# First attention with copied heads, fillers at its head and end, and two weight chunks asked for behind the first batch

## The chip, the cores and the metric
One program runs on all 8 cores of one Trainium2 chip, each core with 2 of the 16 batches. The metric is the device time of the slowest core in microseconds. The median of three runs of the kernel before is 400.61 us (400.33 to 402.68).

## What is computed
Four stages over x (16 batches, 128 tokens, 256 channels) and a context of the same shape. For every batch, a 128 x 256 matrix is seen by the first attention as 128 feature rows and 256 positions; its 8 heads have 16 rows each.

```
qh, kh, vh = (t.reshape(B, 8, 16, 256) for t in (layernorm(x), ctx, ctx))
qk = einsum('bhdq,bhdl->bhql', qh, kh) / sqrt(16)
x  = x + gamma * einsum('bhql,bhdl->bhdq', softmax(qk), vh)
x  = x + moe16(layernorm(x))            # 16 experts, top 4, clipped gate
x  = x + cross_attention(layernorm(x), ctx)   # 16 heads, fp8 rounding
h  = x + causal_attention(rmsnorm(x));  x = x + h + moe8(rmsnorm(h))
```

The cross attention (16 heads over x and over the context) and the causal attention (16 heads, 4 key groups) follow the usual forms; the change touches neither. All matrices are f32 in the reference.

## The kernel before
Per core, every stage is a loop of short steps, written once per engine; `ticks` runs the functions of a step with a lag each (a function of lag 3 works in tick t on step t - 3). Semaphores order the engines.

**First attention** (`layer0_attention`), 16 steps, step u is head u % 8 of batch u // 8. DVE makes the query of one head by subtracting the mean and multiplying by a mask that is zero outside the head's 16 rows (L354, f32, 128 x 256, a ring of 4). PE multiplies the masked query with the context over all 128 rows (L430, two f32 matmuls of 256 columns). DVE takes the row minimum of the negated scores (L359), ACT the exponentials with their sums (L404), DVE the reciprocals (L366), the pool scales the probabilities (L314), PE turns them (L440, four transposes), ACT evacuates them (L412), and PE multiplies with the head's values (L452, two f32 matmuls of 256 columns, values as weights in 32 columns). Every fourth step DVE adds gamma times the result to 64 rows of x (L375). Lags on PE: scores 0, transposes 3, values 4.

**Fillers.** `keep_clock` (L106) issues products of zeros, bf16, 128 x 512, nine ahead of the first attention and eight, two and one around the norms of the mixture.

**Weights** (`Weights`). Each weight chunk is kept as two bf16 parts. `load` (L196) asks on the pool's queue for a chunk, cast to bf16 (upper). Then DVE (L201, in the first attention) or ACT (L210) writes the negated copy, and `lower` (L219) adds the f32 chunk to it in a second DMA with accumulation, which leaves the lower part. `load(n)` waits until chunk n - 4 is negated, `fetch(n)` is `lower(n)` and `load(n + 4)`. There are 16 slots. A chunk of the first mixture is 384 KB per part. The order is written by hand: `BEFORE` says how many chunks are negated on DVE in the first attention, `PAUSES` the steps of the first mixture that ask for none, the tables `LOADS`, `LOWERS` and `NEGATES` the chunks for each step later on. Chunks 0 to 15 belong to the first mixture, 16 to 19 to the context's heads, 20 to 35 to the cross attention.

**Start.** SP asks for x of batch 0, two small tensors, the context of batch 0, both of batch 1, and then 15 small tensors; ACT asks for the transposed context. The pool computes the root for batch 0 (L293, L295), waits for x and context of both batches (L297 to L299), and asks for chunks 0 and 1; the next two follow between the value copies.

**Mixture** (`moe`). DVE starts it with statistics of x (L711), the pool makes the roots, DVE the norms, PE transposes them and computes the router's logits (L628). Each of the 16 steps has 24 matmuls into the hidden layer (L646) and 12 out of it (L683), each bf16 and 256 columns, and needs both parts of its chunk. The context's heads are filled beside its last steps and after it (L871), and the cross attention's first projection is the first L1323.

## Time and profile before

| what | us |
|---|---|
| median of three runs | 400.61 |
| profiled execution | 402.19 |
| its span (core 2, the slowest) | 400.4 |
| spans of the 8 cores | 396.0 to 400.4 |
| PE busy, share of the span | 356.9, 89% |
| DVE | 282.9, 71% |
| ACT | 250.3, 63% |
| POOL | 169.5, 42% |
| weights moved by the pool's queue | 43.00 MB |

The profile is of one execution. Busy time of an engine counts its instructions; a busy PE is not PE at its peak, since matmuls are pipelined and their ends modelled. A matmul in f32 leaves two records, one in bf16 one, a transpose of 128 columns one. The granted clock is TensorE's, as a share of 2.4 GHz.

### The profile page before, as it was taken

What the parts mean: (1) busy time and instruction counts of PE and PEld (TensorE: products, weight loads), DVE (VectorE), ACT (ScalarE), POOL (GpSimd) and SP (SyncE); (2) the same over time, 40 slices, a digit from 0 to 9 for tenths busy, and PEclk for the clock granted to TensorE, in tenths of its full rate; (3) what the DMA queues carried; (4) which work ended last, traced back from release to release, by engine and by line L of the source; (5) the groups of instructions that cost most, each with busy time, mean ns of one, the idle gap of its engine ahead of it and who ended that gap; (6) DMA issues with size and microseconds to landing.
All of it is one profiled execution on the core that took longest, in us unless ns stands there. A gap on an engine that the chain in (4) does not pass through costs nothing.

```text
span 400.4 us, 7884 instructions; the slowest of 8 cores (396.0 to 400.4 us)
## 1 busy us (share of the span) xinstructions
PE 356.9 (89%) x2696; PEld 279.6 (70%) x2696; DVE 282.9 (71%) x862; ACT 250.3 (63%) x586; POOL 169.5 (42%) x230
## 2 busy tenths in 40 slices
PE   6899989999998758889999987876889879999996
PEld 3665558888884347778888876444666647888885
DVE  3699668899996666799999999563645546354444
ACT  2665537465556868999999984065867736654331
POOL 3878922232413244765665645264345431310000
PEclk8999989999999887999999999899899998999999
DMA  4999999999996889588586671829999957899000
GB/s 89 124 144 147 144 151 139 153 153 153 151 152 90 124 119 144 72 124 111 74 119 102 94 107 16 128 26 136 152 150 145 134 77 106 116 155 124 2 0 29
DMA packets 20952, 44.81 MB, mean 112 GB/s; under 512 B 4384, under 2 KB 5424, under 8 KB 20912
## 3 DMA queue, kind: packets, MB, share of 16 engines
q0 software_dynamic: 17280, 43.00, 76.6%
q1 hardware_dynamic: 3488, 1.05, 1.5%
q8 instruction: 22, 0.36, 0.4%
q10 hardware_dynamic: 144, 0.26, 0.2%
q14 instruction: 18, 0.15, 0.1%
HBM read 87.03 MB, written 0.26 MB: 218 GB/s over the span
## 4 chain that ended last, share of the span: by engine, by line
PE 33%; issue 21%; DVE 19%; POOL 17%; DMA 5%; ACT 3%; SPq 1%; POOLq 0%; DVEq 0%; ACTq 0%
PE ps L646 14%; PE ps L683 5%; POOL ca_rstd L1256 5%; POOL w_upper L196 4%; DVE ca_nq L1515 4%; POOL w_lower L219 4%; DMA w_upper<-in_e_w 3%; DVE ca_stats L1489 3%; PE ps L1323 2%; DVE ca_y L1554 2%; POOL a_prob L314 2%; PE ps L1382 2%; PE ps L452 2%; PE ps L430 2%; PE ps L1347 1%
## 5 line engine op out<-in xcount | busy, mean ns | idle before, releaser
L646 PE MATMUL ps<-m_XT,w_upper 128*128 128x256 bf16 x512 | 88.3, 278 | 0.2 <-DVE m_XT L737 0.2
L210 ACT ACTIVATE w_lower<-w_upper 128x1536 bf16<-128x1536 bf16 (+2 forms) x52 | 70.1, 1352 | 8.7 <-DMA w_upper<-in_e_w 8.7
L646 PE MATMUL ps<-m_XT,w_lower 128*128 128x256 bf16 x256 | 71.1, 278 | 0.0
L646 PEld LDWEIGHTS ps<-m_XT,w_upper 128*128 128x128 bf16 x512 | 50.9, 100 | 7.8 <-DVE m_XT L737 1.0
L683 PE MATMUL ps<-w_upper,m_hT 128*128 128x256 bf16 x256 | 43.6, 273 | 0.8 <-DVE x L832 0.6
L1323 PE MATMUL ps<-w_upper,ct_xs 128*128 128x256 bf16 (+1 forms) x256 | 36.5, 258 | 3.1 <-DVE ct_xs L1103 2.8
L683 PE MATMUL ps<-w_lower,m_hT 128*128 128x256 bf16 x128 | 34.9, 273 | 0.0
L606 ACT ACTIVATE m_hT<-m_hid 128x512 bf16<-128x512 f32 x32 | 20.0, 626 | 23.7 <-DVE m_hid L798 16.7
L1237 POOL TENSOR_TENSOR ca_prob<-ca_prob,ca_rsum 128x512 f32<-128x512 f32 x16 | 16.8, 1049 | 33.6 <-DVE ca_rsum L1547 33.6
L811 DVE TENSOR_TENSOR m_hT<-m_hid,m_hT 128x512 bf16<-128x512 f32 x32 | 22.0, 687 | 12.7 <-ACT m_hT L606 12.7
L219 POOL DMA_DIRECT2D w_lower<-in_e_w x16 | 14.2, 889 | 38.4 <-ACT w_lower L210 35.4
L1323 PE MATMUL ps<-w_lower,ct_xs 128*128 128x256 bf16 (+1 forms) x128 | 30.0, 258 | 0.0
L1446 ACT ACTIVATE ca_qk<-ps,cs_hw 128x256 f32<-128x256 f32 (+1 forms) x64 | 27.8, 538 | 3.0 <-PE ps L1336 3.0
L1323 PEld LDWEIGHTS ps<-w_upper,ct_xs 128*128 128x128 bf16 x256 | 23.9, 102 | 6.9 <-DVE ct_xs L1103 2.1
L683 PEld LDWEIGHTS ps<-w_upper,m_hT 128*128 128x128 bf16 x256 | 24.9, 98 | 4.6 <-DVE m_hT L811 1.6
L646 PEld LDWEIGHTS ps<-m_XT,w_lower 128*128 128x128 bf16 x256 | 25.5, 100 | 3.5
L219 POOL DMA_DIRECT2D w_lower<-in_b_w x16 | 14.2, 890 | 29.6 <-ACT w_lower L210 28.5
L806 DVE TENSOR_TENSOR m_hid<-ps,m_sig 128x512 f32<-128x512 f32 x16 | 11.1, 691 | 22.2 <-ACT m_sig L598 22.2
L1256 POOL TENSOR_TENSOR ca_rstd<-ca_var,half 128x6 f32<-128x6 f32 x16 | 22.0, 1377 | 10.7 <-DVE ca_var L1507 10.7
L1435 ACT ACTIVATE ca_prob<-ps,ca_nmax 128x128 f32<-128x128 f32 x64 | 22.8, 379 | 5.7 <-DVE ca_nmax L1540 5.7
L1264 POOL TENSOR_TENSOR da_nq<-da_ra,da_rb 128x512 f32<-128x512 f32 (+1 forms) x16 | 14.5, 968 | 23.2 <-DVE da_rb L1531 23.2
L598 ACT ACTIVATE m_sig<-ps 128x512 f32<-128x512 f32 x16 | 9.5, 596 | 23.4 <-PE ps L646 23.1
(230 smaller groups left out, 952.2 us busy)
## 6 DMA issues: line engine op xcount, KB each, us to landing
w_upper<-in_b_w POOLq DMA_DIRECT2D x16, 384.0 KB, 11.1
w_lower<-in_b_w POOLq DMA_DIRECT2D x16, 384.0 KB, 11.1
w_upper<-in_e_w POOLq DMA_DIRECT2D x16, 384.0 KB, 11.0
w_lower<-in_e_w POOLq DMA_DIRECT2D x16, 384.0 KB, 11.8
w_upper<-in_c_w POOLq DMA_DIRECT2D x16, 320.0 KB, 8.5
w_lower<-in_c_w POOLq DMA_DIRECT2D x16, 320.0 KB, 7.2
w_upper<-in_d_w POOLq DMA_DIRECT2D x4, 384.0 KB, 8.1
w_lower<-in_d_w POOLq DMA_DIRECT2D x4, 384.0 KB, 7.8
```

The costliest lines, as they stand in the source:

```text
L196: pool.dma_start(self.parts[0][:, s, cols], self.chunks[n]).then_inc(self.upper_in[r], 16)
L210: act.activation(self.parts[1][:, s, cols], self.parts[0][:, s, cols], ACT.Copy, scale=-1.0).then_inc(self.negated, 1)
L219: pool.dma_start(self.parts[1][:, s, cols], self.chunks[n], accum_op=ALU.add).then_inc(self.lower_in[r], 16)
L606: act.activation(hT[:, s, 0].rearrange("p f t -> p (f t)"), hid[:, s, :], ACT.Copy).then_inc(h_hi, 1)
L646: mm = pe.matmul(GU[:, 2 * (u % 2) + half, blocks(f)], w.part(a, FIRST + u, at, at + P), XT[:, b, ch, :], start=(ch == 0 and (a, b) == PRO ...
L683: mm = pe.matmul(OUT[:, e % 2 * B + t, 0:D], hT[:, u % 2, b, f, t * P:(t + 1) * P], w.part(a, FIRST + u, at, at + D), start=(part == 0 and ...
L811: dve.tensor_tensor(hT[:, s, 1].rearrange("p f t -> p (f t)"), hid[:, s, :], hT[:, s, 0].rearrange("p f t -> p (f t)"), ALU.subtract).then ...
L1237: eng.tensor_tensor(prob[:, p], prob[:, p], rsum[:, p, :, None].to_broadcast([P, 4, P]), ALU.mult).then_inc(p_ok, 1)
L1256: pool.tensor_tensor(rstd[:, p, :], var[:, p, :], k.half[:, 0:NH], ALU.pow).then_inc(rstd_ok, 1)
L1323: mm = pe.matmul(QKV[:, bank, lo * P:hi * P], tokens(which, xpart, ch, b), weights, start=(ch == 0 and (wpart, xpart) == PRODUCTS[0]), sto ...
L1435: ins = act.activation(prob[:, p, h, :], S[:, h * P:(h + 1) * P], ACT.Exp, bias=nmax[:, p, h:h + 1], scale=-1.0, accum_out=sums[:, p, h:h ...
L1446: ins = act.activation(qk[:, p, a:b, :].rearrange("p h d -> p (h d)"), TQ[:, a // 4, a % 4 * P:(a % 4 + b - a) * P], ACT.Identity, bias=hw ...
```

## The change
- **Queries and contexts by copied heads.** Normalised x, and the context times -1/4, are each split in an upper and a lower bf16 part (DVE `query_upper`, `query_lower`, `context_lower`, ACT `context_upper`). A 0/1 matrix `pick`, made once on DVE, lets PE copy the 16 rows of two heads four times each into 128 rows of one bank (`spread_pair`, four bf16 matmuls of 256 columns); the copies hold upper and lower parts so that a product over a head's 64 rows is the sum of all four combinations. DVE copies the bank to bf16 (`stacked`). Scores are then bf16 over 64 rows.
- **Values.** The turned probabilities are the weights, 128 x 128, and the values with a column of ones (17 columns) are streamed: four f32 matmuls a head. The last column is the sum, so ACT sums nothing, and the pool scales nothing. DVE divides once a batch (`divided`), PE turns the result (`turn_out`), DVE adds it to x (`update`, 128 rows).
- **Buffers and lags.** Three banks of scores instead of four, four buffers of probabilities; PE's transposes have lag 2, values lag 3.
- **Fillers.** 12 for 9 at the start, 7 inside the first `spread_pair`, 3 behind it, 2 in each of the ticks 0 and 1, 2 ahead of each of the last two transposes, 4 ahead of the last `turn_out`, 10 for 8 before the mixture.
- **Start and weights.** The context of batch 0 is asked for directly behind x of batch 0. The pool waits for it alone before it asks for chunks 0 and 1; chunks 2 and 3 follow the value copy (one instruction) and the second root. The pool's fetches no longer stand between steps. DVE negates chunk n in step 2n + 4 instead of 2n + 5 by lag; `BEFORE` is 6 for 7, and pauses and the cross attention's tables move one place.

```diff
@@ -79,11 +79,10 @@
         def _(sp):
             for b in range(B):
                 sp.dma_start(self.x[:, b, :], io["x"][:, b, :]).then_inc(self.x_in[b], 16)
+                sp.dma_start(self.ctxn[:, b, :], io["ctx"][:, b, :]).then_inc(self.ctx_in[b], 16)
                 if b == 0:
-                    for n in names[:2]:
-                        sp.dma_start(self.small[n][:], io[n]).then_inc(self.first_in, 16)
-                sp.dma_start(self.ctxn[:, b, :], io["ctx"][:, b, :]).then_inc(self.ctx_in[b], 16)
-            for n in names[2:]:
+                    sp.dma_start(self.small["gamma"][:], io["gamma"]).then_inc(self.first_in, 16)
+            for n in names[1:]:
...
-    BEFORE = 7
-
-    PAUSES = (4, 9, 14)
+    BEFORE = 6
...
+
+    PAUSES = (2, 7, 12)
...
-        "c": {**{u: [28 + u] for u in range(8)}, **{u: [27 + u] for u in range(9, 16)}},
+        "c": {u: [27 + u] for u in range(16)},
...
-        "c": {**{u: [24 + u] for u in range(12)}, 13: [36], 14: [37], 15: [38]},
+        "c": {u: [23 + u] for u in range(16)},
...
-        "c": {**{u: [25 + u] for u in range(11)}, 11: [36], 12: [37], 13: [38], 14: [39], 15: [40]},
+        "c": {0: [24], 1: [25, 26], **{u: [25 + u] for u in range(2, 16)}},
...
         root(0)
-        for b in range(B):
-            pool.wait_ge(x_in[b], 16)
-            pool.wait_ge(ctx_in[b], 16)
+        pool.wait_ge(ctx_in[0], 16)
         w.load(pool, 0)
         w.load(pool, 1)
         pool.wait_ge(k.ctxT_in, 16)
...
+        pool.wait_ge(made, 3)
+        pool.tensor_copy(v[:, :, 0:DQ], k.ctxT[:].rearrange("p c b (h d) -> p (c b h) d", d=DQ)).then_inc(v_ok, 1)
+        root(1)
+        w.load(pool, 2)
+        w.load(pool, 3)
+        for n in range(w.BEFORE - 1):
+            w.fetch(pool, n)
+            if n == 1:
                 pool.wait_ge(k.ctx_hi, 1)
                 pool.tensor_tensor(k.ctx2[:, 1], k.ctxT[:], k.ctx2[:, 0], ALU.subtract).then_inc(k.ctx_lo, 1)
-        later = lambda u: root(u) if u else None
-        ticks(STEPS, [(0, value), (0, later), (2, scale), (0, load), (4, fetch), (2, ctx_lower)])
     @block.vector
     def _(dve):
...
+        dve.memset(pick[:], 0.0).then_inc(picked, 1)
+        dve.wait_ge(picked, 1)
+        dve.wait_ge(k.consts, 1)
+        heads = ident[:].rearrange("p (h r) -> p h r", r=DQ)[:, :, None, :].to_broadcast([P, H, 2, DQ])
+        for part in range(2):
+            for kind, at in ((0, slice(part, COPIES, 2)), (1, slice(2 * part, 2 * part + 2))):
+                ins = dve.tensor_copy(pick[:, kind, part].rearrange("p (h s r) -> p h s r", s=COPIES, r=DQ)[:, :, at, :],
+                                      heads)
+        ins.then_inc(pick_ok, 1)
...
+        def context_lower(b):
+            dve.wait_ge(c_hi, b + 1)
+            dve.scalar_tensor_tensor(out=parts[:, 1, 1, b, :], in0=ctxn[:, b, :], scalar=SCALE,
+                                     in1=parts[:, 1, 0, b, :], op0=ALU.mult, op1=ALU.subtract).then_inc(c_lo, 1)
+
+        def query_upper(b):
+            dve.wait_ge(rstd_ok, b + 1)
+            dve.tensor_scalar(xn[:, b, :], x[:, b, :], mv[:, b, 0:1], rstd[:, b:b + 1],
+                              ALU.subtract, ALU.mult).then_inc(normed, 1)
+            dve.wait_ge(normed, b + 1)
+            dve.tensor_copy(parts[:, 0, 0, b, :], xn[:, b, :]).then_inc(x_hi, 1)
+
+        def query_lower(b):
+            dve.wait_ge(x_hi, b + 1)
+            dve.tensor_tensor(parts[:, 0, 1, b, :], xn[:, b, :], parts[:, 0, 0, b, :], ALU.subtract).then_inc(x_lo, 1)
+
+        def stacked(j):
+            dve.wait_ge(spread, j + 1)
+            if j >= 2:
+                dve.wait_ge(scores_ok, 2 * j - 2)
+            dve.tensor_copy(stack[:, j % 2].rearrange("p k t -> p (k t)"), RS).then_inc(stack_ok, 1)
...
+        def divided(b):
+            dve.wait_ge(pv_ok, H * (b + 1))
+            dve.reciprocal(rsum[:, b, :, None], weighed(b)[:, :, DQ:VC]).then_inc(recip_ok, 1)
+            dve.wait_ge(recip_ok, b + 1)
+            dve.tensor_tensor(att[:, b].rearrange("p c (h d) -> p (c h) d", d=DQ), weighed(b)[:, :, 0:DQ],
+                              rsum[:, b, :, None].to_broadcast([P, DC * H, DQ]), ALU.mult).then_inc(att_ok, 1)
+
+        def update(b):
+            dve.wait_ge(att_turned, b + 1)
+            dve.wait_ge(k.first_in, k.FIRST)
+            dve.scalar_tensor_tensor(out=x[:, b, :], in0=R[:, b, 0:D], scalar=gamma[:, 0:1], in1=x[:, b, :],
+                                     op0=ALU.mult, op1=ALU.add).then_inc(x_ok, 1)
+        measure(0)
+        context_lower(0)
+        query_upper(0)
+        query_lower(0)
+        stacked(0)
+
+        def pairs(u):
+            if u % 2 == 1 and u // 2 + 1 < PAIRS:
+                stacked(u // 2 + 1)
+
+        def others(u):
+            if u == 0:
+                measure(1)
+            elif u == 2:
+                query_upper(1)
+                query_lower(1)
+            elif u == 3:
+                context_lower(1)
+            elif u == STEPS // 2:
                 k.cross.make(dve)
+            elif u == H + 3:
+                divided(0)
+            elif u == H + 5:
+                update(0)
         def negate(u):
-            n = u // 2 - 1
+            n = u // 2 - 2
             if u % 2 == 0 and 0 <= n < w.BEFORE:
                 w.negate_on_vector(dve, n)
-            elif u == STEPS - 1:
-                w.negate_on_vector(dve, w.BEFORE)
-        ticks(STEPS, [(-1, measure), (-1, query), (0, minimum), (1, reciprocal), (1, cross_scales), (3, negate),
-                      (5, update)])
+        ticks(STEPS, [(0, pairs), (0, minimum), (0, others), (0, negate)])
+        w.negate_on_vector(dve, w.BEFORE)
+        divided(1)
+        update(1)
...
+        def context_upper(b):
+            act.wait_ge(ctx_in[b], 16)
+            act.activation(parts[:, 1, 0, b, :], ctxn[:, b, :], ACT.Copy, scale=SCALE).then_inc(c_hi, 1)
...
+        def others(u):
+            if u == 0:
+                context_upper(1)
+            elif u == 1:
                 act.wait_ge(k.ctxT_in, 16)
                 act.activation(k.ctx2[:, 0], k.ctxT[:], ACT.Copy).then_inc(k.ctx_hi, 1)
...
-        ticks(STEPS, [(1, exps), (3, evacuate), (1, ctx_upper)])
+        context_upper(0)
+        ticks(STEPS, [(1, exps), (1, others), (2, evacuate)])
...
-        k.keep_clock(pe, 9)
+        k.keep_clock(pe, 12)
         pe.wait_ge(k.consts, 1)
+        pe.wait_ge(pick_ok, 1)
+        def spread_pair(j):
+
+            b, g = j // GROUPS, j % GROUPS
+            if j:
+                pe.wait_ge(stack_ok, j)
+            for kind, ready in ((1, c_lo), (0, x_lo)):
+                if j == 0 and kind == 0:
+                    k.keep_clock(pe, 7)
+                pe.wait_ge(ready, b + 1)
+                for part in range(2):
+                    mm = pe.matmul(RS[:, kind * D:(kind + 1) * D], pick[:, kind, part, g * P:(g + 1) * P],
+                                   parts[:, kind, part, b, :], start=(part == 0), stop=(part == 1))
+            mm.then_inc(spread, 1)
+
+        def pairs(u):
+            if u % 2 == 0 and u // 2 + 1 < PAIRS:
+                spread_pair(u // 2 + 1)
+            if u < 2:
+                k.keep_clock(pe, 2)
...
+            j, rows = u // 2, slice(u % 2 * ROWS, (u % 2 + 1) * ROWS)
+            pe.wait_ge(stack_ok, j + 1)
+            if u >= LOGITS:
+                pe.wait_ge(exp_ok, u - (LOGITS - 1))
             for c in range(DC):
-                mm = pe.matmul(S[:, u % SLOTS, c * D:(c + 1) * D], qm[:, u % SLOTS, c * P:(c + 1) * P],
-                               ctxn[:, b, :], start=True, stop=True)
+                mm = pe.matmul(S[:, u % LOGITS, c * D:(c + 1) * D], stack[rows, j % 2, 0, c * P:(c + 1) * P],
+                               stack[rows, j % 2, 1, :], start=True, stop=True)
             mm.then_inc(scores_ok, 1)
...
         def turn(u):
-            pe.wait_ge(prob_ok, u + 1)
+            pe.wait_ge(exp_ok, u + 1)
             if u >= 2:
                 pe.wait_ge(evac_ok, u - 1)
+            if u >= STEPS - 2:
+                k.keep_clock(pe, 2, 3 + u % 2)
...
+            if u == 0:
+                pe.wait_ge(v_ok, 1)
+            for qc in range(DC):
+                for lc in range(DC):
+                    mm = pe.matmul(R[:, b, (qc * H + h) * VC:(qc * H + h + 1) * VC],
+                                   probT[:, u % 2, lc, qc * P:(qc + 1) * P], v[:, (lc * B + b) * H + h, :],
+                                   start=(lc == 0), stop=(lc == DC - 1))
             mm.then_inc(pv_ok, 1)
-        ticks(STEPS, [(0, scores), (3, turn), (4, weighted)])
-    return x_ok, 2 * B
+
+        def turn_out(b):
+            pe.wait_ge(att_ok, b + 1)
+            for c in range(DC):
+                mm = pe.transpose(R[:, b, c * P:(c + 1) * P], att[:, b, c, :], ident[:])
+            mm.then_inc(att_turned, 1)
+
+        def others(u):
+            if u == H + 4:
+                turn_out(0)
+        spread_pair(0)
+        k.keep_clock(pe, 3)
+        ticks(STEPS, [(0, scores), (0, others), (2, turn), (3, weighted), (0, pairs)])
+        k.keep_clock(pe, 4)
+        turn_out(1)
+    return x_ok, B
...
-        k.keep_clock(pe, 8)
+        k.keep_clock(pe, 10)
```

## Rows read from the trace of the kernel before

**Rows 1.** Slices of the page, 40 of 10 us each: busy tenths.
```profile
PE   6899989999998758889999987876889879999996
...
DMA  4999999999996889588586671829999957899000
```

**Rows 2.** Chain that ended last, by time: start us, us, what.
```profile
8.10 0.57 issue
...
15.58 0.98 PE ps L452 x4
16.56 1.06 PE ps L430 x4
17.62 0.44 PE ps L440 x4
...
54.79 1.08 PE ps L628 x8
...
66.73 1.31 PE ps L683 x12
```

**Rows 3.** Busy us by engine in stretches, TensorE clock, DMA share, GB/s.
```profile
15.00:45.00 30.00, 29.30 (x145) 18.01 (x143) 26.48 (x51) 19.71 (x65) 24.49 (x35) 1.00 1.03 146
...
8.00:12.00 4.00, 4.00 (x12) 2.83 (x11) 2.98 (x8) 2.04 (x8) 3.24 (x9) 0.60 0.52 35
...
330.00:332.00 2.00, 1.97 (x13) 1.17 (x12) 1.64 (x5) 1.32 (x4) 0.00 (x0) 1.00 1.08 144
```

**Rows 4.** Timeline of TensorE: start us, us, instructions.
```profile
1.20 3.68 PE L106 MATMUL ps<-still 128*128 128x512 bf16 x9 [1.20 <-DVE still L101]
6.90 5.53 PE L430 MATMUL ps<-ctxn,a_qm 128*128 128x256 f32 x16 [2.02 <-DVE a_qm L354]
...
50.44 1.90 PE L106 MATMUL ps<-still 128*128 128x512 bf16 x8
...
115.03 0.38 PE L646 MATMUL ps<-m_XT,w_upper 128*128 128x256 bf16 x2
...
137.84 0.59 PE L1323 MATMUL ps<-w_upper,ct_xs 128*128 128x256 bf16 x2 [1.33 <-DVE ct_xs L1103]
...
330.68 1.06 PE L628 MATMUL ps<-s_e_rw,m_fT 128*128 128x8 f32 x8
331.60 0.38 PE L106 MATMUL ps<-still 128*128 128x512 bf16 x1
```

**Rows 5.** Timeline of DVE: start us, us, instructions.
```profile
46.50 1.88 DVE L201 TENSOR_SCALAR w_lower<-w_upper 128x1536 bf16<-128x1536 bf16 x1 [0.31 <-DMA w_upper<-in_b_w]
50.55 0.49 DVE L375 SCALAR_TENSOR_TENSOR x<-ps,s_gamma,x 64x256 f32<-64x256 f32 x1 [2.17 <-PE ps L452]
51.14 0.43 DVE L711 BATCH_NORM_STATS2 b_stats<-x 128x6 f32<-128x256 f32 x1
```

**Rows 6.** Groups by line and form, 0 to 75 us: count, busy us, mean ns, idle before.
```profile
L354 DVE TENSOR_SCALAR a_qm<-x,a_mv,a_rmask 128x256 f32<-128x256 f32 x16 | 15.2, 957 | 0.1
...
L359 DVE TENSOR_REDUCE a_nmax<-ps 128x2 f32<-128x512 f32 x16 | 11.0, 688 | 6.0 <-PE ps L430 5.9
...
L737 DVE TENSOR_TENSOR m_XT<-m_fT,m_XT 128x256 bf16<-128x256 f32 x2 | 0.8, 422 | 0.0
```

**Rows 7.** Timeline of the pool engine (GpSimd): start us, us, instructions.
```profile
5.47 0.57 POOL L295 TENSOR_TENSOR a_rstd<-a_rstd,half 128x1 f32<-128x1 f32 x1
8.68 1.34 POOL L196 DMA_DIRECT2D w_upper<-in_b_w  x2 [2.64 <-DMA ctxn<-in_ctx]
...
93.56 0.87 POOL L219 DMA_DIRECT2D w_lower<-in_b_w  x1 [2.51 <-ACT w_lower L210]
...
129.80 0.92 POOL L219 DMA_DIRECT2D w_lower<-in_c_w  x1 [0.39 <-ACT w_lower L210]
```

**Rows 8.** DMA requests issued at 93.56 and 129.80: KB, us to landing.
```profile
w_lower<-in_b_w POOLq DMA_DIRECT2D x1, 384.0 KB, 12.8
...
w_lower<-in_c_w POOLq DMA_DIRECT2D x1, 320.0 KB, 8.2
```

More of the change, by code:

```diff
@@ L101, in _, with keep_clock @@
             dve.memset(self.still[:], 0.0).then_inc(self.still_ok, 1)
-    def keep_clock(self, pe, times):
+    def keep_clock(self, pe, times, bank=3):
         for _ in range(times):
-            pe.matmul(self.ps[:, 3, :], self.still[:, 0:P], self.still[:], start=True, stop=True)
+            pe.matmul(self.ps[:, bank, :], self.still[:, 0:P], self.still[:], start=True, stop=True)
     def sem(self, name, scope=None):
@@ L251, in layer0_attention @@
     DQ = P // H
-    PAIR = 2 * DQ
-    SLOTS = 4
-    HALF = P // 2
+    GROUPS = H // 2
+    COPIES = 4
+    ROWS = COPIES * DQ
+    VC = DQ + 1
     STEPS = B * H
-    FIRST = [0] + [b * H - 6 for b in range(1, B)]
+    PAIRS = STEPS // 2
+    LOGITS, PROBS = 3, 4
+    SCALE = -float(DQ) ** -0.5
     sb = lambda n, s, dt=F32: k.sb(scope, f"a_{n}", s, dt)
@@ L360, in minimum @@
                               AX.X, ALU.min).then_inc(min_ok, 1)
-        def reciprocal(u):
-            dve.wait_ge(exp_ok, u + 1)
-            if u >= SLOTS:
-                dve.wait_ge(prob_ok, u - (SLOTS - 1))
-            dve.reciprocal(rsum[:, u % SLOTS, :], sums[:, u % SLOTS, :]).then_inc(recip_ok, 1)
-        def update(u):
-            h, b = u % H, u // H
-            if h % 4 != 3:
-                return
-            dve.wait_ge(pv_ok, u + 1)
-            n = h // 4
-            rows = slice(n * HALF, (n + 1) * HALF)
-            dve.scalar_tensor_tensor(out=x[rows, b, :], in0=R[rows, n, 0:D], scalar=gamma[rows, 0:1],
-                                     in1=x[rows, b, :], op0=ALU.mult, op1=ALU.add).then_inc(x_ok, 1)
```

120 lines of the change are left out of this document (34 added, 86 removed).

## The prediction
> **What bounds the kernel now.** I read the slices of the page first [rows 1]. PE is nearly full, and the first five slices, to some 51 us, are the first attention; the DMA engines are full from the second slice to the twelfth. Then the chain of what ended last, inside that stretch [rows 2]. From 14 to 27 us it never leaves TensorE: values (L452) 0.98, scores (L430) 1.06, transposes (L440) 0.44, over and over. One such round, 0.98 + 1.06 + 0.44 = 2.48 us, is one head of one batch, and there are 16. From 15 to 45 us PE is busy 29.30 of 30.00 us at full clock, DVE 26.48, the pool 24.49, ACT 19.71 [rows 3]: the stage is PE's, and what idles beside it costs nothing. It begins with the first score at 6.90 and ends, for its successor, with the mixture's first statistics at 51.14 [rows 4, 5]. The mixture behind it fills PE and the DMA engines at once (slices 7 to 12 of [rows 1]). So the change has two prices: what it takes off PE before 51 us, and whether the weights can follow an earlier mixture.
>
> **What the change does to PE in the stage.**
> - Scores, 32 matmuls, f32 over 128 rows now. After it they are bf16 over 64 rows and 256 columns. No row shows that; the nearest are bf16 matmuls of 256 columns over 128 rows, 12 in 1.31 us on the chain [rows 2], 0.11 each. From below half of that isn't excluded (the two heads' halves side by side); from above 0.27, half of the f32 one's 0.53. I take 0.11, as the columns are the same: 3.5 us.
> - Transposes, 64, unchanged at 0.44 us a head: 7.0 us.
> - Values: two f32 matmuls a head of 256 streamed columns now. After it four, which load 128 x 128 f32 probabilities as weights and stream 17 columns. Nearest is the router's L628, f32, 128 x 128 weights, 8 columns: its four matmuls (eight records) start at 330.68 and the next form at 331.60, at full clock [rows 3, 4], 0.23 each. Lower bound 0.11, a transpose, which also loads 128 columns of f32; upper bound 0.27, the same four in 1.08 us on the chain at 54.79 [rows 2]. I take 0.23: 64 x 0.23 = 14.7 us, the largest term, and hardly below today's 16 x 0.98 = 15.7.
> - New: spreading head rows, four bf16 matmuls of 256 columns for each of seven further pairs, 28 x 0.11 = 3.1 us; fillers inside the loop, 8 x 0.21 (eight take 1.90 with their end [rows 4]) = 1.7 us.
>
> Sum 30.0 us. To it 0.5 us for the first value group, which waits for minimum, exponentials and evacuation, and 0.1 us a head for handovers, 1.6: 32.1 us, 2.0 a head.
>
> **Where it starts and ends.** The root of batch 0 is ready at 6.04 (5.47 + 0.57 [rows 7]), as now. Normalised values, upper and lower part follow at some 0.4 each (the mixture's subtraction of the same size is 0.42 [rows 6]): 7.3. In PE's order stand 12 fillers at 0.41 (nine take 3.68 now [rows 4]), to 6.1, two matmuls of the context's half, and seven more fillers, 1.5 us at the fast pace, to 7.9; two matmuls to 8.2. The bank's copy to bf16 is priced by the minimum, which reads the same 512 columns in 0.69 [rows 6]: 8.9, first score 9.1, against 6.90. With the seven fillers at 0.41 it is 10.5. Last value matmul: 9.1 + 32.1 = 41.2. Tail: reciprocal 0.2, product 0.5, two transposes with their landing 0.4, update 0.49 (today's, half as many rows [rows 5]), four handovers 0.3: statistics at 43.1 where they stand at 51.14. **The stage gives 8.0 us.**
>
> **What stays hidden.** DVE loses 16 query masks, 15.2 us [rows 6], and the reciprocals. It keeps 16 minima and gains seven copies at 0.67 apiece back to back, 15.4 us; six negations, the cross scales, the second batch's parts and the divisions are 8 us more. 23 us from 8.9 on lie under PE's 32; if DVE lost 9 us it would set the end. The pool loses its 16 normalisations and value copies, ACT its accumulator reads; both had room beside PE already [rows 3], and now only their latency counts, two steps for each. On DVE the negation of chunk 6 stands ahead of the last division and waits for that chunk's upper part. Today it waits for chunk 7's until 46.50 [rows 5]; a pair of transfers, 0.79 MB at 146 GB/s [rows 3], is 5.4 us, so chunk 6's is there at 41.1, less what the queue starts earlier.
>
> **The weight queue.** The first two chunks wait today for both batches and go out at 8.68. After it the pool waits for the first context, which I estimate there at 5.0 (it is asked for next to x, whose statistics the pool's 5.47 already follows), but its root of batch 0 stands ahead and ends at 6.04 [rows 7]; with the 0.57 us of issue that the chain shows at 8.10 [rows 2], 6.6. I give the queue 2.1 us (bounds 0 and 2.6). Chunks 2 and 3 go out behind the value copy and the second root, near 11.5, but 0.79 MB stand before them, so the queue has no hole. Chunk 6 lands at 39.0: ahead of 41.2. In the mixture every landing is 2.1 earlier and every need 8.0 earlier. Tightest is the lower part of chunk 15, issued 93.56, landed 12.8 later at 106.4, while PE begins its step at 115.03 [rows 4, 7, 8]: slack 8.6, then 2.7. ACT's negations of the late chunks move by one or two steps with the pauses and cover themselves. Behind the mixture all chunk numbers stand one place back: the second cross chunk takes the place of the request at 129.80, which landed 8.2 later at 138.0, where the first projection starts at 137.84 [rows 4, 7, 8]. Slack about zero, so I charge 0.4 us (bounds 0 and 1.5). Beyond it the DMA slices have air (5 to 8 tenths) and the last two phases' turns aren't touched; the gain is kept. The two extra fillers ahead of the mixture's transposes, 0.4 us, I take as covered by its statistics and roots, which today begin 0.7 us after the fillers do [rows 4, 5] and hold the transposes back longer; bare they would cost 0.4.
>
> **Sum.** The profiled execution took 402.19 us, its span 400.4. 402.19 - 8.0 + 0.4 = 394.6; the median of the three runs, 400.61, lies 1.6 lower: **393.0 us**.
>
> **Rivals.**
> - *Cheap values, then the weights set the end.* At 0.11 each the values save another 7.7 us on PE, which ends at 33.5. But chunk 6 lands at 39.0, its negation takes 0.5 and the tail 1.8: 41.3, a gain of 9.8, of which 0.5 more is lost on the way through the mixture: 391.7. For it speaks L440, against it L628.
> - *Changing the array's shape costs.* A step goes twice between 64 rows and 128. Today it goes twice between 32 columns and 128 and has 0.33 us beyond bare streaming (2.48 - 0.44 - 16 x 0.107, f32 streaming four times and 0.107 being one pass by the 12 in 1.31 less their handover). If all of that is the price, 0.23 a step comes on top of mine, 3.7 us: 396.7. The two L430 take 1.06 and the two L452 0.98 for the same columns [rows 2], so something is paid at a change. By the Trainium skill (TensorEngine Tiling (Array Packing), Tiling Modes, Key Properties) a change of tiling mode drains the engine; the rows are in line with that and don't prove it.
> - *The weights take it back.* If the queue starts no earlier and a pair takes 5.7 us, not 5.4, chunk 15 is 12 x 0.3 = 3.6 us later, the mixture waits 3 us and the cross attention 1.5: 397.5.
> - *Slower than before.* From 8 to 12 us, behind 2.02 us of idle PE, the granted clock is 0.60 [rows 3, 4], 1.2 GHz for most of it. The new loop has more short waits. A step at half clock costs 1.8 us more; the gain is gone with 4.4 such steps, and with 7 of the 16 the kernel is over 1% slower: eight would give 407. Against it: PE remains the bound and so seldom waits.
>
> **Chances.** Forecast 0.58 (its own range 391 to 395), cheap values 0.14, changes of shape 0.15, weights 0.08, clock 0.05. The range for 8 in 10 reaches down to 389.5 (cheap values with all 2.6 us of the queue and nothing lost behind it, 390.3, less 0.8 for the bank's cast and the divisions, which I priced without rows of their own) and up to 398 (changes of shape with a late start of 1.4 us). About 1% is what a measurement of this kernel can tell from no change, so faster means under 396.6: the first two cases, half of the third, a third of the fourth, 0.82; within 1% 0.12; slower 0.06.
>
> **What the new profile would show.** First score near 9.1; a PE step of 2.0 us; value groups of four in 0.92; no wait for a chunk on DVE before 39 us; the mixture's statistics near 43; PE solid through the mixture; the first cross projection about 7.6 us earlier. Value groups near 0.45 and DVE waiting for chunk 6 show the first rival; steps over 2.2 us with gaps around the scores the second; ACT or PE waiting for weights in the mixture the third; a clock under 0.9 between 15 and 40 us the fourth. The forecast is wrong where DVE sets the stage or the first score comes later than 10.5.

## The result and the profile after

| | before | after |
|---|---|---|
| median of the slowest core, us | 400.47 (398.95 to 402.68, 4 runs) | 415.75 (415.15 to 417.01, 4 runs) |
| ratio | | 1.0399, 95% interval 1.0345 to 1.0452 |
| profiled execution, us | 402.19 | 417.01 |
| its span on the slowest core, us | 400.4 | 415.2 |

The change makes the kernel 4.0% slower, where 1.9% faster was forecast. In some executions one die is slower than the other; here and below these are in the medians and ranges and not in the ratios. The page, of the slowest core, shows the same three rows as [rows 1], with the clock's:

```profile
span 415.2 us, 7991 instructions; the slowest of 8 cores (386.9 to 415.2 us)
...
PE   8999999999999864878999997788697979999996
...
PEclk9755557999999988899999999989899999999999
DMA  6997861899999979768988895457999988799000
```

PE is as full as before, so its row doesn't show where the time went. The DMA row now falls to 1 tenth in the seventh slice, where it was at 9: on core 4 GpSimd asks for no weights from 53 to 69 us, as it waits for the first attention to end. The new thing is the third row: from the third slice to the sixth the granted clock is at 5 tenths. The cores differ, and that is the key to the rest (span, mean granted clock):

```profile
core 2: 388.9 us, clock 0.978
...
core 4: 415.2 us, clock 0.918
core 5: 414.8 us, clock 0.926
...
core 7: 386.9 us, clock 0.978
```

Six cores need 408 to 415 us, two need 387 and 389. Five of the six (0, 1, 3, 4 and 6) lose the clock between 15 and 18 us, core 5 only later. The stretches of core 2, one of the fast ones, and of core 4, the slowest, are the same kind of row as [rows 3] (busy us by engine, then TensorE's clock, DMA share, GB/s):

```profile
core 2: us, PE busy (x) PEld busy (x) DVE busy (x) ACT busy (x) POOL busy (x), PEclk, DMA share, GB/s
...
15.00:20.00 5.00, 5.00 (x44) 4.32 (x43) 3.47 (x6) 3.68 (x9) 1.46 (x2) 1.00 1.02 144
20.00:45.00 25.00, 25.00 (x198) 19.91 (x198) 14.99 (x37) 14.03 (x32) 8.51 (x12) 1.00 1.05 153
...
core 4: us, PE busy (x) PEld busy (x) DVE busy (x) ACT busy (x) POOL busy (x), PEclk, DMA share, GB/s
12.00:15.00 3.00, 2.85 (x24) 2.07 (x21) 2.93 (x7) 3.00 (x8) 0.95 (x2) 1.00 0.75 119
15.00:20.00 5.00, 5.00 (x30) 3.90 (x28) 2.60 (x5) 2.79 (x8) 1.46 (x2) 0.63 0.97 135
20.00:60.00 40.00, 40.00 (x181) 32.53 (x182) 13.80 (x31) 14.47 (x33) 8.34 (x11) 0.50 0.88 119
```

Up to 15 us the two cores are alike. From 20 us on core 4 has the granted clock at 0.50, the 1.2 GHz level, for the rest of the stage, and gets through fewer products in 40 us (181) than core 2, at 2.4 GHz, in 25 (198). What TensorE did on core 4 as the clock fell, in its timeline:

```profile
15.65 1.15 PE L493 MATMUL ps<-a_v,a_probT 128*128 128x17 f32 x8
16.64 1.01 PE L454 MATMUL ps<-a_parts,a_pick 128*128 128x256 bf16 x4
17.59 0.60 PE L470 MATMUL ps<-a_stack 64*128 64x256 bf16 x2
18.12 1.11 PE L482 MATMUL ps<-ident,a_prob 128*128 128x128 f32 x4
19.03 1.73 PE L493 MATMUL ps<-a_v,a_probT 128*128 128x17 f32 x8
20.69 0.60 PE L470 MATMUL ps<-a_stack 64*128 64x256 bf16 x2
```

The engine wasn't idle: the last idle time before the fall is 0.15 us, at 13.84. The value group (L493), 0.96 on core 2, takes 1.15, the next one 1.73; transposes (L482) take 1.11 where core 2 has 0.66, scores (L470) 0.60 where it has 0.39. From the scores at 17.59 to those at 20.69 a head lasts 3.10 us, and one with a spread (L454) 3.95 further on: 3.5 on average, against 1.93 on core 2. It adds up to the stage's end: the mixture's first statistics stand at 66.51 on core 4 and at 43.92 on core 2, 22.6 later, which is about fourteen heads at 1.6. The two spans differ by 26.3.

Core 5 loses its clock in another way. Its timeline, first DVE's line, then TensorE's:

```profile
32.85 0.20 DVE L1087 RECIPROCAL cs_inv<-s_c_in_scale 128x8 f32<-128x8 f32 x1 [9.23 <-DMA s_b_db<-in_b_db]
...
25.47 0.96 PE L493 MATMUL ps<-a_v,a_probT 128*128 128x17 f32 x8
34.78 0.60 PE L470 MATMUL ps<-a_stack 64*128 64x256 bf16 x2 [8.34 <-DVE a_stack L352]
...
36.22 1.72 PE L493 MATMUL ps<-a_v,a_probT 128*128 128x17 f32 x8
```

and its stretch from 40 to 60 us, columns as above:

```profile
40.00:60.00 20.00, 20.00 (x91) 16.74 (x90) 5.87 (x12) 7.24 (x16) 2.85 (x4) 0.50 0.97 134
```

DVE waits 9.23 us for the last small tensor (`s_b_db`) before it makes the cross-attention scales in step 8. It feeds TensorE the next bf16 stack, so TensorE has 8.34 us of gap; behind it the clock is 0.50 and stays there. Two things made that wait. DVE reaches step 8 at 23.6 us, where core 2 of the kernel before reached it at 28.3. And the tensor landed late: the first line is its request on core 2 of the kernel before (KB, us to landing), the second on core 5 of the changed kernel.

```profile
s_b_db<-in_b_db SPq DMA_DIRECT2D x1, 16.0 KB, 13.7
...
s_b_db<-in_b_db SPq DMA_DIRECT2D x1, 16.0 KB, 19.5
```

In the kernel before it landed between 23.0 and 25.9 us on all cores, in the changed kernel between 16.1 and 34.6; on core 5 at 32.8. So 4.7 us of the 9.23 come from reaching the step earlier, and 4.5 would have been waited for even at 28.3. What scatters the landings stays open; with the pool's requests late again (`late_requests` below) they still lie between 16.7 and 28.7.

### The profile page after: what moved, and what is told of

The parts are those of the page before. It is cut to its first block, busy times and chain, and to the rows that moved or that the text cites. A ratio compares the mean times of both kernels' runs of the same rounds, so it can differ in the third digit from the quotient of the medians.

```text
span 415.2 us, 7991 instructions; the slowest of 8 cores (386.9 to 415.2 us)
## 1 busy us (share of the span) xinstructions
PE 374.3 (90%) x2793; PEld 298.9 (72%) x2793; DVE 274.6 (66%) x850; ACT 249.1 (60%) x557; POOL 149.9 (36%) x199
## 4 chain that ended last, share of the span: by engine, by line
PE 43%; DVE 19%; issue 18%; POOL 12%; ACT 4%; DMA 4%; POOLq 0%; DVEq 0%; ACTq 0%
PE ps L702 14%; PE ps L493 6%; PE ps L739 5%; POOL ca_rstd L1312 5%; DVE ca_nq L1571 4%; DMA w_upper<-in_e_w 4%; PE ps L105 3%; PE ps L482 3%; POOL w_lower L218 3%; DVE ca_stats L1545 3%; POOL w_upper L195 3%; PE ps L1379 2%; DVE ca_y L1610 2%; PE ps L1438 2%; PE ps L470 2%
## 5 line engine op out<-in xcount | busy, mean ns | idle before, releaser
L702 PE MATMUL ps<-m_XT,w_upper 128*128 128x256 bf16 x512 | 85.5, 273 | 0.5 <-DVE m_XT L793 0.5
L209 ACT ACTIVATE w_lower<-w_upper 128x1536 bf16<-128x1536 bf16 (+2 forms) x53 | 71.5, 1354 | 10.5 <-DMA w_upper<-in_e_w 10.2
L702 PE MATMUL ps<-m_XT,w_lower 128*128 128x256 bf16 x256 | 69.8, 273 | 0.0
L702 PEld LDWEIGHTS ps<-m_XT,w_upper 128*128 128x128 bf16 x512 | 49.9, 98 | 7.0 <-DVE m_XT L793 1.1
L493 PEld LDWEIGHTS ps<-a_v,a_probT 128*128 128x128 f32 x128 | 27.6, 317 | 0.4 <-ACT a_probT L432 0.4
L432 ACT ACTIVATE a_probT<-ps 128x512 f32<-128x512 f32 x16 | 9.6, 599 | 28.3 <-PE ps L482 28.2
L493 PE MATMUL ps<-a_v,a_probT 128*128 128x17 f32 x128 | 26.4, 348 | 0.2 <-ACT a_probT L432 0.2
L105 PE MATMUL ps<-still 128*128 128x512 bf16 x77 | 25.0, 467 | 1.2 <-DVE still L100 1.2
```

What stands on the lines that cost most here:

```text
L105: pe.matmul(self.ps[:, bank, :], self.still[:, 0:P], self.still[:], start=True, stop=True)
L209: act.activation(self.parts[1][:, s, cols], self.parts[0][:, s, cols], ACT.Copy, scale=-1.0).then_inc(self.negated, 1)
L493: mm = pe.matmul(R[:, b, (qc * H + h) * VC:(qc * H + h + 1) * VC], probT[:, u % 2, lc, qc * P:(qc + 1) * P], v[:, (lc * B + b) * H + h, :] ...
L702: mm = pe.matmul(GU[:, 2 * (u % 2) + half, blocks(f)], w.part(a, FIRST + u, at, at + P), XT[:, b, ch, :], start=(ch == 0 and (a, b) == PRO ...
```

## The experiments

All ran beside the kernel before, in three groups, where it had medians of 403.68, 404.14 and 404.77 us. Ratios are against that of the same group. Clock losses are counted in the profiled execution, from each core's stretches, up to 40 us; a loss in the last microseconds of the stage is named where it matters. Where other executions are counted, it is by the cores' spans, which show that a core lost much time and not where.

**One filler per head** (`fill1`): a 512-column product of zeros ahead of every head's transposes.

```diff
-            if u >= STEPS - 2:
-                k.keep_clock(pe, 2, 3 + u % 2)
+            k.keep_clock(pe, 2 if u >= STEPS - 2 else 1, 3 + u % 2)
```

> The changed kernel with one filler (bf16, 512 columns, 0.21 us at the full clock) ahead of the transposes of each of the first 14 heads; the last two keep their two. Theory A (the clock falls because the new head streams few columns while PE loads 128 x 128 f32 weights): granted clock 1.00 from 15 to 45 us on every core, value groups of eight records in 0.82 us instead of 1.7, slowest core's span 389 to 393, time 391 to 395; the 14 fillers cost at most 3.0 us of it. Theory B (the clock falls by the short waits of PE at the start of the loop, some 0.15 us, and stays down): the waits are as before, so the clock falls on most cores near 17 us all the same, time 415 to 420. Theory C (the chip gives less current to cores whose weight queue starts earlier): also no change, 415 to 420.

Measured: 414.75 us (412.92 to 416.55), ratio 1.028 (1.022 to 1.034). The median hardly moves, but the cores do: six of eight keep the clock and end at 391 to 393 us, none falls near 17 us. Cores 2 and 7 (408.7 and 411.5) fall later. TensorE's timeline on core 2:

```profile
32.32 0.60 PE L470 MATMUL ps<-a_stack 64*128 64x256 bf16 x2 [4.72 <-DVE a_stack L352]
```

and the stretch from 34 to 60 us, of core 2 and then of core 0:

```profile
34.00:60.00 26.00, 26.00 (x115) 20.74 (x114) 7.15 (x14) 8.55 (x19) 4.28 (x6) 0.50 0.82 121
...
34.00:60.00 26.00, 24.66 (x190) 19.39 (x192) 16.27 (x50) 13.84 (x27) 7.42 (x13) 1.00 0.92 139
```

The gap of 4.72 us is once more DVE's wait for the small tensors (5.94 us). The filler keeps the clock, but doesn't bring it back: behind the gap core 2 stays at 0.50 although every head has its filler. So there are two ways to lose the clock, and since the slowest core sets the time, closing one of them gives little: theory A's 391 to 395 us missed, its cores' spans and clock near 17 us didn't.

**Four narrow products per head** (`narrow`): in the filler's place four further instructions a head, each of only 17 columns.

```diff
                 k.keep_clock(pe, 2, 3 + u % 2)
+            else:
+                for _ in range(4):
+                    pe.matmul(ps[:, 3 + u % 2, 0:VC], k.still[:, 0:P], k.still[:, 0:VC], start=True, stop=True)
```

> The same place as in the run with one filler per head, but each filler is four bf16 products of 17 columns, so PE has as much to do in time (0.2 to 0.3 us by its weight loads) and hardly streams more. Theory A (few streamed columns): the clock still falls to 0.50 near 17 us on most cores, time 415 to 425. Theory that PE must only be busy more of the time: the clock stays, time 391 to 396. Theories B and C: falls, 415 to 425.

Measured: 415.06 us (413.68 to 417.42), ratio 1.032 (1.026 to 1.038). In the profiled execution seven cores keep the clock and core 5 falls behind a gap of 9.0 us, so theory A, which had most cores fall near 17 us, missed here. One execution doesn't separate this edit from the filler; `narrow_scales_late` below does.

**Values of 32 columns** (`wide32`): each head's value block is padded from 17 to 32 columns, and nothing else is added.

```diff
-    VC = DQ + 1
+    VC = 2 * DQ
...
-            dve.reciprocal(rsum[:, b, :, None], weighed(b)[:, :, DQ:VC]).then_inc(recip_ok, 1)
+            dve.reciprocal(rsum[:, b, :, None], weighed(b)[:, :, DQ:DQ + 1]).then_inc(recip_ok, 1)
```

> The value matmuls stream 32 columns (16 values and 16 columns of ones) where the change streams 17; nothing else differs. 64 x 15 f32 columns more in each stage, about 0.1 us a head if they show at all, none if the weight loads hide them. Theory A: more streamed columns per head, so fewer cores fall or they fall later; time between 390 and 414. Theories B and C: 415 to 418, as the changed kernel.

Measured: 410.23 us (406.42 to 441.38), ratio 1.015 (1.008 to 1.022). Seven of eight cores keep the clock (387 to 393 us); core 2 falls behind a gap of 4.7 us, again from the wait in step 8. In another of the four executions four cores need 404 to 407 us.

**The requests late again** (`late_requests`): the second part of the change undone in the pool's wait.

```diff
-        pool.wait_ge(ctx_in[0], 16)
+        for b in range(B):
+            pool.wait_ge(x_in[b], 16)
+            pool.wait_ge(ctx_in[b], 16)
```

> The changed kernel with the pool waiting for x and context of both batches again before it asks for the first two chunks. Theory A and B: the clock falls as in the changed kernel, 415 to 417, since at half clock nothing waits for weights in the stage. Theory C (the earlier weight queue takes the clock): clock 1.00 again and 390 to 395. On a core whose clock stays, the wait of DVE for chunk 6 ends about 2 us later than at 40.6.

Measured: 415.34 us (413.69 to 419.67), ratio 1.031 (1.024 to 1.038). Four cores fall near 17 us without a gap and two behind gaps of 3.5 and 4.0 us. The pool's earlier requests aren't the cause. Nor do they bring the weights sooner, as far as the stage shows: DVE's wait for chunk 6, expected to end 2 us later than at 40.6, ends at 39.24 and 38.08 on cores 1 and 7, which keep their clock.

**The scales behind the heads** (`scales_late`): the wait of step 8 is moved to where the small tensors have long landed.

```diff
-            elif u == STEPS // 2:
-                k.cross.make(dve)
...
         ticks(STEPS, [(0, pairs), (0, minimum), (0, others), (0, negate)])
+        k.cross.make(dve)
```

> The changed kernel with one move: the cross attention's scales, for which DVE waits on all small tensors, are made behind the 16 heads instead of in step 8. In the changed kernel that wait holds DVE for 5.9 and 9.2 us on two of eight cores, since the last small tensor lands up to 19.5 us after its request. Theory D (two ways to lose the clock: the wait in step 8 on some cores, and the thin stream of the heads near 17 us on others): no wait for small tensors in the stage and no PE gap of several us on any core, but a good part of the cores still falls to 0.50 near 17 us; time 410 to 416. Theory E (the wait alone is the cause): clock 1.00 on all cores, 387 to 392.

Measured: 417.31 us (416.10 to 421.32, six executions) against 404.14, no interval; 410 to 416 was expected. Three to five cores end over 407 us in each. In the profiled execution no core's stage has a gap left, and still the clock goes on cores 0, 2 and 6, here on core 0:

```profile
15.00:20.00 5.00, 5.00 (x33) 3.88 (x32) 2.94 (x6) 3.10 (x8) 1.46 (x2) 0.70 1.10 131
20.00:45.00 25.00, 25.00 (x115) 20.34 (x115) 9.08 (x16) 9.61 (x23) 6.49 (x9) 0.50 0.92 128
```

The wait alone isn't the cause either: with it gone, the fall at 17 us remains.

**Both at once** (`fill1_scales_late`): the two diffs above, of `fill1` and `scales_late`, together.

```diff
-            if u >= STEPS - 2:
-                k.keep_clock(pe, 2, 3 + u % 2)
+            k.keep_clock(pe, 2 if u >= STEPS - 2 else 1, 3 + u % 2)
...
+        k.cross.make(dve)
```

> One filler a head and the scales behind the heads. With one filler alone no core fell near 17 us, and the two of eight that fell had PE idle for 4.7 and 6.3 us behind DVE's wait in step 8. Theory D: all cores keep 1.00 through the stage, spans 388 to 393, time 391 to 395, faster than the kernel before by 2 to 3%. If a core still falls, it falls without a gap, and theory D's account of the second way is wrong.

Measured: 401.18 us (398.96 to 401.70, six executions), ratio 0.989 with a wide interval (0.971 to 1.008). So it is perhaps 1% faster than the kernel before and not shown to be; the 391 to 395 us of theory D missed. What it said of the clock holds: in the profiled execution all eight cores have 1.00 in every stretch from 15 to 45 us, and in the six executions all 48 cores end between 390 and 400 us.

**Wider values and late scales** (`wide32_scales_late`): the diffs of `wide32` and `scales_late`.

```diff
-    VC = DQ + 1
+    VC = 2 * DQ
...
+        k.cross.make(dve)
```

> Value matmuls of 32 columns and the scales behind the heads, no filler added. Theory D: as with one filler, 390 to 394, if the 15 further columns are enough on all cores; a fall near 17 us on one core in some executions would put the slowest at 405 to 415.

Measured: 399.34 us (397.65 to 429.78, four executions), against 404.14; no interval. In the profiled execution all eight cores have 1.00 from 15 to 45 us. The 390 to 394 us expected missed.

**Narrow products and late scales** (`narrow_scales_late`): the diffs of `narrow` and `scales_late`.

```diff
+                for _ in range(4):
+                    pe.matmul(ps[:, 3 + u % 2, 0:VC], k.still[:, 0:P], k.still[:, 0:VC], start=True, stop=True)
...
+        k.cross.make(dve)
```

> Four narrow products of 17 columns a head and the scales behind the heads. Streamed columns per time fall by this against the changed kernel. If the share of streamed columns decides near 17 us, cores fall there, 405 to 416; if the number of matmuls or the busy time does, none falls, 390 to 395.

Measured: 415.15 us (413.01 to 417.93, six executions), no interval. Core 6 falls near 17 us and cores 0 and 1 lose the clock between 35 and 40. Two stretches of core 6, and one of core 5, which keeps it up to 40 us:

```profile
15.00:20.00 5.00, 5.00 (x37) 3.84 (x37) 2.75 (x5) 2.65 (x7) 1.46 (x2) 0.66 1.01 151
20.00:45.00 25.00, 25.00 (x139) 20.29 (x139) 9.09 (x16) 8.84 (x21) 5.54 (x8) 0.50 0.96 134
...
20.00:45.00 25.00, 25.00 (x227) 20.53 (x227) 13.39 (x32) 14.06 (x32) 8.32 (x11) 0.95 1.05 159
```

More instructions of the same short kind only make the fall rarer (one or two cores end over 407 us per execution instead of three to five); longer products end it, whether added as fillers or as the values' 15 further columns.

**The early requests alone** (`early_only`): in the kernel before, context 0 asked for behind x 0, and the pool waits for it alone.

```diff
+                sp.dma_start(self.ctxn[:, b, :], io["ctx"][:, b, :]).then_inc(self.ctx_in[b], 16)
                 if b == 0:
                     for n in names[:2]:
                         sp.dma_start(self.small[n][:], io[n]).then_inc(self.first_in, 16)
-                sp.dma_start(self.ctxn[:, b, :], io["ctx"][:, b, :]).then_inc(self.ctx_in[b], 16)
...
-        for b in range(B):
-            pool.wait_ge(x_in[b], 16)
-            pool.wait_ge(ctx_in[b], 16)
+        pool.wait_ge(ctx_in[0], 16)
```

> The kernel before with the second part of the change alone: context 0 is requested directly behind x 0, and GpSimd requests weight chunks 0 and 1 once context 0 has landed, without waiting for batch 1. Theory (the earlier requests are harmless, the clock falls through the first attention's own TensorE stream): no core's granted clock falls to 0.50 in the first attention, and as TensorE, not the weights, bounds that stage in the kernel before, the time is that of the kernel before within 0.5% (398 to 402 us). Rival (the earlier requests disturb the stage): cores fall to 0.50 between 15 and 45 us and the time is 408 us or more. Second rival (the two chunks come sooner and the mixture gains): 1 to 2 us faster.

Measured: 403.70 us (402.15 to 405.51, 12 executions), ratio 0.9985 (0.9966 to 1.0003). The granted clock from 12 to 45 us is 1.00 on all eight cores. As the theory says: harmless, and next to worthless while TensorE sets the stage. In the kernel before it is 1.00 on seven; core 1 falls to 0.50 at 14 us, behind a gap of 1.93 us, and is back at 1.00 from 18 us on.

**A wait put into the kernel before** (`before_scales_at4`): its cross scales made behind head 4 instead of 8.

```diff
-            if u == STEPS // 2:
+            if u == 4:
                 k.cross.make(dve)
```

> The kernel before with one edit: VectorE makes the cross-attention scales, for which it waits for all small tensors, behind head 4 instead of behind head 8, so about 10 us earlier, at 18.4 us instead of 28.3; the last small tensor lands at about 25 us. Theory (a wait of VectorE that starves TensorE for some microseconds makes the granted clock fall, and it stays down to the end of the stage): VectorE waits 5 to 8 us, TensorE shows a gap of 4 to 7 us at 20 to 26 us, behind it the clock is 0.50 on many cores, and the time is 412 to 422 us. Rival (a thicker TensorE stream, 1.9 us busy of 2.4 with 256-column matmuls, brings the clock back at once): the gap costs its own length, 404 to 408 us, with the clock at 1.00 again two or three steps behind it. Second rival (the gap is absorbed by the weights' wait later): 400 to 402 us.

Measured: 411.16 us (409.27 to 412.32), ratio 1.016 (1.013 to 1.018), between the ranges of theory (412 to 422) and rival (404 to 408). The timeline of core 0, first DVE's line, then TensorE's:

```profile
24.04 0.20 DVE L1031 RECIPROCAL cs_inv<-s_c_in_scale 128x8 f32<-128x8 f32 x1 [6.16 <-DMA s_b_db<-in_b_db]
...
25.68 2.08 PE L430 MATMUL ps<-ctxn,a_qm 128*128 128x256 f32 x4 [4.71 <-DVE a_qm L354]
...
33.23 1.13 PE L430 MATMUL ps<-ctxn,a_qm 128*128 128x256 f32 x4
...
35.71 1.13 PE L430 MATMUL ps<-ctxn,a_qm 128*128 128x256 f32 x4
```

and its stretches:

```profile
24.00:28.00 4.00, 2.31 (x7) 1.85 (x8) 3.93 (x14) 1.02 (x4) 2.38 (x4) 0.54 0.19 12
28.00:32.00 4.00, 4.00 (x14) 2.14 (x13) 2.76 (x6) 1.51 (x5) 3.30 (x6) 0.60 1.01 147
32.00:45.00 13.00, 13.00 (x65) 8.00 (x64) 12.39 (x19) 8.52 (x27) 10.56 (x16) 1.00 1.05 136
```

The wait of 6.16 us makes a gap of 4.71, and behind it the clock falls, as the theory says; but it is back at 1.00 from 32 us on, some two heads later, and a head lasts 2.48 again (33.23 to 35.71). So the rival's half of the expectation held as well: the old stream, 256-column products, has its clock back within some 8 us, and the gap costs 6.4 us in all (411.16 - 404.77). The changed kernel's stream doesn't get it back before the stage ends, as the stretches of cores 4 and 5 above show, and so a wait costs more there: `fill1`, with waits of 5.94 and 7.49 us, ends at 408.7 and 411.5 us on the cores that waited and at 391 to 393 on the others, 17 to 20 us sooner. Of the smallest gaps here, 3.4 us, one on each of cores 3, 4 and 7, the first two were followed by 0.52 and 0.57 and the third by no fall.

**Fillers in the first half only** (`fill1_first8_scales_late`).

```diff
                 k.keep_clock(pe, 2, 3 + u % 2)
+            elif u < 8:
+                k.keep_clock(pe, 1, 3 + u % 2)
...
+        k.cross.make(dve)
```

> The changed kernel with the cross scales made behind the 16 heads and one filler product ahead of the transposes of heads 0 to 7 only; heads 8 to 13 have none. Theory (the thin stream must be thickened in every step, wherever it is thin the clock can fall): cores fall to 0.50 in the second half of the stage, between 30 and 45 us, 2 to 5 of 8 per run, and the slowest core gives 408 to 416 us. Rival (only the beginning, near 17 us, is exposed; once the clock has held there it holds): no core falls and the time is 398 to 401 us.

Measured: 400.76 us (397.92 to 417.45), ratio 0.990 (0.986 to 0.994). Seven cores of the profiled execution hold 1.00 through 45 us. The eighth, core 5, falls at the very end of the stage (0.79 from 40 to 45 us) and has 1.00 again from 48 us on, behind the ten fillers that stand ahead of the mixture. The theory (a fall in the unfilled half on two to five cores) missed; the rival, that mainly the beginning is exposed, is nearer, with two reserves: core 5's late fall, and the execution of 417.45 us, in which the four cores of die 0 needed 406 to 416 us and of which no trace tells where. Cores 0 and 1 of `narrow_scales_late` fell after 35 us as well. Why the beginning is the more exposed part stays open.

**The best version again** (`wide32_scales_late_b`): the kernel of `wide32_scales_late`, unchanged.

```diff
-    VC = DQ + 1
+    VC = 2 * DQ
...
+        k.cross.make(dve)
```

> The version of the run wide32_scales_late a second time, beside the kernel before on another occasion: values products of 32 columns instead of 17, cross scales behind the 16 heads. Theory (both ways of losing the clock are closed, and what is left of the change is its gain): no core falls in the first attention in any execution, and the time is 1.0 to 1.8% below the kernel before (394 to 398 us where that is 400.5). Rival (the earlier ratio of 0.988 was the kernel before being slow on that occasion): ratio 0.995 to 1.005.

Measured: 399.44 us (397.46 to 400.70) against 404.77, ratio 0.9854 (0.9826 to 0.9882): 1.5% faster than the kernel before, and by the two ratios 5.2% faster than the changed kernel (0.9854 / 1.0399 = 0.948). TensorE's timeline on core 2:

```profile
23.80 0.98 PE L492 MATMUL ps<-a_v,a_probT 128*128 128x32 f32 x8
24.61 0.60 PE L453 MATMUL ps<-a_parts,a_pick 128*128 128x256 bf16 x4
```

and a stretch of it:

```profile
20.00:45.00 25.00, 25.00 (x201) 20.23 (x201) 15.00 (x35) 14.48 (x32) 8.34 (x11) 1.00 1.06 159
```

The wider value group takes 0.98 where the narrow one took 0.96, and its successor starts 0.81 after it (23.80 to 24.61), as it did at 0.82 there (15.49 to 16.31 on core 2, in the rows further down). The 15 further columns cost nothing. As expected, the gain lies between 1.0 and 1.8%; all eight cores of the profiled execution hold 1.00 from 15 to 45 us, and no core in the six ends over 399 us.

## Why the prediction was wrong

The step that failed is the one on the slower rival: "Against it: PE remains the bound and so seldom waits." It took idle time of TensorE as the only thing that lowers the clock, by the one row it had (0.60 behind 2.02 us of idle, [rows 3, 4]). Cores 0 and 4 fell with no idle time over 0.15 us in their rows from 7 us on, inside a stream of short products. And TensorE did wait, 8.34 us on core 5, since a second step was missing: "the cross scales" stand in the sum of what DVE does under PE's 32 us, but not their wait for the small tensors. On core 2 of the kernel before these had landed 2.5 us ahead of step 8; in the changed kernel step 8 comes 4.7 us sooner and the last tensor up to 9 us later. The rival's price was close (1.8 us per head at half clock, eight heads for 407 us; measured 1.6 and about fourteen heads). Its mechanism, "more short waits", was not what five cores show, and its chance of 0.05 was far too low.

By the Trainium skill (TensorE: Matmul & The Clock Gate, HAM oscillation) it is idle gaps between bursts that bring the slow clock. The traces agree for the gaps of 3.5 to 9.0 us in the changed kernel and its variants, each of which was followed by a fall; they don't agree for core 4, which fell with 0.15 us idle before it.

Point by point, on the cores that kept their clock (the timeline of core 2, TensorE's lines, then two of DVE's, then one of TensorE's):

```profile
8.91 0.39 PE L470 MATMUL ps<-a_stack 64*128 64x256 bf16 x2
...
14.68 0.39 PE L470 MATMUL ps<-a_stack 64*128 64x256 bf16 x2
...
15.49 0.96 PE L493 MATMUL ps<-a_v,a_probT 128*128 128x17 f32 x8
16.31 0.60 PE L454 MATMUL ps<-a_parts,a_pick 128*128 128x256 bf16 x4
16.84 0.39 PE L470 MATMUL ps<-a_stack 64*128 64x256 bf16 x2
...
18.55 0.39 PE L470 MATMUL ps<-a_stack 64*128 64x256 bf16 x2
...
40.13 1.92 PE L493 MATMUL ps<-a_v,a_probT 128*128 128x17 f32 x16
41.90 1.02 PE L105 MATMUL ps<-still 128*128 128x512 bf16 x4
...
40.61 0.56 DVE L200 TENSOR_SCALAR w_lower<-w_upper 128x1536 bf16<-128x1536 bf16 x1 [3.53 <-DMA w_upper<-in_b_w]
...
43.92 0.43 DVE L767 BATCH_NORM_STATS2 b_stats<-x 128x6 f32<-128x256 f32 x1
...
130.73 0.59 PE L1379 MATMUL ps<-w_upper,ct_xs 128*128 128x256 bf16 x2 [1.33 <-DVE ct_xs L1159]
```

- First score 9.1 forecast, 8.91. A step of 2.0: 3.87 us for two heads, one with a spread, from the scores at 14.68 to those at 18.55: 1.93 each. Value groups of four 0.92: 0.82 from start to start, so L628's price was nearer than a transpose's but 0.10 high.
- Last value at 41.2: the values make room for the fillers (L105) at 41.90. Statistics at 43.1: 43.92, so the stage gives 7.2 instead of 8.0 (51.14 in [rows 5]).
- No wait of DVE for a chunk before 39 us: on core 2 it waits for chunk 6 from 37.1 until 40.61, 1.6 later than the forecast landing at 39.0; on core 7 it doesn't wait. It hides, as forecast, but on core 2 with little left: the stage couldn't have ended much sooner by cheaper values. The 2.1 us that the queue was to gain are not borne out, as `late_requests` had the chunk no later.
- The first cross projection 7.6 us earlier: 137.84 to 130.73, 7.1, on core 2. The gain is carried through the mixture. The span of core 2 is 11.5 us shorter (400.4 to 388.9); the other 4.4 came behind the cross projection, where the sum has nothing, and stay unexplained.
- Rivals: cheap values no (0.82, not 0.45). A price for changing the array's shape: with it a step would be 2.2, and the step of 1.93 leaves no room for 0.23 on top. By the Trainium skill (TensorEngine Tiling (Array Packing), Tiling Modes, Key Properties) a change of tiling mode drains the engine; the trace shows no cost of that size for it. Weights: no.

With the clock kept on all cores, in `wide32_scales_late_b`, the ratio 0.9854 of 400.5 us is 394.6, inside the forecast's own range of 391 to 395; that kernel has two further edits, so this is an estimate for the change. So the terms of the sum for the stage were right to within a microsecond or two; the condition under which they hold, the clock at 2.4 GHz, was assumed, and it failed on six cores of eight.

**What stays open.** Longer products keep the clock: the values' 15 further columns do it and change nothing else in TensorE's stream. Which property of the stream lets the clock fall wasn't isolated further: every variant has the transposes and the values' f32 weight loads, and no run took either away. Nor is it known why cores 2 and 7 were spared in one execution and others in the next, nor why the beginning is the exposed part.

## What to carry over

When a change replaces long streams of TensorE by many short products with large weight loads, price the stage at both clocks: PE "busy 5.00 of 5.00" isn't a sign that the clock is kept, and on eight cores a single core that loses it sets the time. When a stage gets faster, look up every wait for a transfer behind which its feeder engines stand, here one that had 2.5 us to spare and was reached 4.7 us sooner, and allow for a transfer that lands later than in the profile of before. Widening short products where the weight load hides the columns is a free remedy; test remedies in pairs, as each alone left the median at 410 to 417 us. Both together gave 1.5% with the wider values; with one filler a head a gain wasn't shown.

## What the runs showed of the hardware

- The clock fell without idle time, and then stayed at 0.50 with TensorE busy 40.00 of 40.00 us; the kernel before, put through a gap of 4.71 us, was back at 1.00 within 8 us.
- One 512-column product a head kept the clock, but didn't bring it back once it was lost (`fill1`, core 2: 0.50 from 34 to 60 us).
- Cores of one program part ways: in the changed kernel's four executions two, none, three and none of eight ended below 390 us.
- With the clock kept in the first attention, the mixture behind it shows a level between the two. In `fill1_scales_late`, a stretch of core 0 and the same of core 4:

```profile
66.00:70.00 4.00, 4.00 (x33) 3.33 (x31) 2.92 (x7) 2.03 (x3) 1.42 (x2) 0.81 1.04 135
...
66.00:70.00 4.00, 4.00 (x39) 3.59 (x38) 3.64 (x8) 2.21 (x3) 0.67 (x2) 1.00 1.05 138
```

All four cores of die 0 have 0.81 there at the same time with TensorE fully busy, while all four of the other die have 1.00. The Trainium skill (TensorE: Matmul & The Clock Gate, The HAM clock gate, Seeing it yourself) describes a current limit that takes a whole die to 13/16 of the clock, 0.81, once three of its cores run dense matmuls; the rows agree with the level and with its being the die's. In the profile of the kernel before, the stretch from 60 to 75 us is at 1.00 on all cores; in that of `early_only` it is at 0.89 to 0.91, so the level isn't the change's own. Part of the difference between the 389 us of the changed kernel's core 2 and the 395 to 397 us of die 0 in that run comes from it; how much wasn't measured.
